# Attention sums on TensorE: both block additions as fp32 matmuls on the identity, head and token norms in transposed layout

**Profiler page.** The page is one execution under the profiler, slowest core; times in us unless marked ns, Lnnn a source line. Parts: engine busy times, 40 slices in busy tenths (PEclk is TensorE's granted clock), DMA queues, the critical chain, the costliest instruction groups (busy, mean ns, idle before and its releaser), DMA issues.

```text
span 123.2 us, 2015 instructions; the slowest of 8 cores (120.1 to 123.2 us)
## 1 busy us (share of the span) xinstructions
PE 96.3 (78%) x706; PEld 88.8 (72%) x706; DVE 83.0 (67%) x162; ACT 67.3 (55%) x181; POOL 67.2 (55%) x90
## 2 busy tenths in 40 slices
PE   5966299789608937964778989799999999999900
PEld 5942276769508936953667879799999999999900
DVE  0072299969999999979998997879945972100110
ACT  1225307997077216516689788688577533644320
POOL 4044069989996891587447658446643614521020
PEclk9999959999975699999999999999999999999995
DMA  1669971000000000000000000000000100100101
GB/s 62 121 146 320 274 264 72 6 0 0 0 0 3 0 3 0 5 0 3 0 0 0 0 5 0 0 0 0 5 0 0 43 5 5 43 0 0 48 0 48
DMA packets 3452, 4.56 MB, mean 37 GB/s; under 512 B 368, under 2 KB 2160, under 8 KB 3440
## 3 DMA queue, kind: packets, MB, share of 16 engines
q1 hardware_dynamic: 2864, 3.88, 10.4%
q10 hardware_dynamic: 576, 0.52, 1.8%
HBM read 3.88 MB, written 0.52 MB: 36 GB/s over the span
## 4 chain that ended last, share of the span: by engine, by line
PE 32%; DVE 10%; ACT 3%; POOL 3%; issue 3%; POOLq 1%; DVEq 0%; ACTq 0%
PE ffn_ps L965 7%; PE ffn_ps L963 7%; PE misc_ps L985 6%; PE qkv_ps L965 4%; PE qkv_ps L963 4%; DVE xn L774 2%; DVE attn_ps L729 2%; PE ffn_ps L939 2%; PE qkv_ps L939 1%; ACT attn_sq L574 1%; POOL arg_mid L404 1%; DVE gate_act L794 1%; POOL rstd_mid L410 1%; DVE gate_act L787 1%; PE misc_ps L845 1%
## 5 line engine op out<-in xcount | busy, mean ns | idle before, releaser
L841 PE MATMUL ffn_ps<-ident 128*128 128x128 f32 x138 | 20.3, 300 | 2.2 <-POOL ident L373 1.5
L841 PEld LDWEIGHTS ffn_ps<-ident 128*128 128x128 f32 x138 | 19.1, 214 | 3.1 <-POOL ident L373 1.5
L302 POOL TENSOR_TENSOR kv_prods<-qkv_sb 128x1024 f32<-128x1024 f32 x4 | 11.4, 2847 | 3.9 <-DVE qkv_sb L695 3.9
L610 ACT ACTIVATE h_act<-ffn_ps,columns_sb 128x256 f32<-128x256 f32 x21 | 9.9, 473 | 6.1 <-PE ffn_ps L965 6.0
L963 PE MATMUL ffn_ps<-gate_act_hi,h_hi 128*128 128x256 f32 x44 | 11.8, 295 | 0.0
L884 PE MATMUL attn_ps<-w_prods,ident 128*128 128x128 f32 x48 | 8.0, 321 | 4.5 <-DVE attn_u L743 4.5
L334 POOL TENSOR_TENSOR gate_act_lo<-gate_act,gate_act_hi 128x256 fp32r<-128x256 f32 x10 | 7.5, 754 | 7.0 <-ACT gate_act_hi L598 3.8
L334 POOL TENSOR_TENSOR h_act_lo<-h_act,h_act_hi 128x256 fp32r<-128x256 f32 x11 | 8.1, 741 | 5.8 <-DVE h_act_hi L799 4.1
L884 PEld LDWEIGHTS attn_ps<-w_prods,ident 128*128 128x128 f32 x48 | 7.4, 234 | 5.3 <-DVE attn_u L743 4.7
L965 PE MATMUL ffn_ps<-gate_act_lo,h_hi 128*128 128x256 f32 x44 | 11.2, 283 | 0.0
L963 PE MATMUL ffn_ps<-h_act_hi,h_hi 128*128 128x256 f32 x40 | 10.2, 284 | 0.0
(11 more groups left out here) (128 smaller groups left out, 303.3 us busy)
## 6 DMA issues: line engine op xcount, KB each, us to landing
h_full<-in_h_t SPq DMA_DIRECT2D x2, 1024.0 KB, 15.9
xs<-in_x ACTq DMA_DIRECT2D x4, 128.0 KB, 7.9
f_full<-in_f_t SPq DMA_DIRECT2D x1, 512.0 KB, 14.1
out<-x SPq DMA_DIRECT2D x4, 128.0 KB, 1.8
w_sb<-in_w SPq DMA_DIRECT2D x1, 320.0 KB, 12.0
wqk_sb<-in_wqk SPq DMA_DIRECT2D x1, 256.0 KB, 4.1
rows_sb<-in_rows SPq DMA_DIRECT2D x1, 134.0 KB, 8.8
columns_sb<-in_columns SPq DMA_DIRECT2D x1, 8.5 KB, 5.1
```

Of the source, the lines that this page charges most:

```text
L302: compute.tensor_tensor(kv_prods[:, t % KV_RING, :].rearrange("p (e d h) -> p e d h", d=HD, e=HD), k_ap, v_ap, ALU.mult).then_inc(kv_prods ...
L610: nc.scalar.activation(act_full[name][:, p % 2, j, :], ffn_bank(name, p, j), ACT.Gelu, scale=scale[:, j:j + 1]).then_inc(full_ready[name], 1)
L841: nc.tensor.matmul(ffn_ps[:, FFN_BANKS - 1, 0:PT], ident[:, :], ident[:, :], start=True, stop=True)
```

**Old kernel.**

| what | before |
|---|---|
| median of the timed runs | 124.14 us |
| lowest of the timed runs | 123.48 us |
| span of the profiled execution, slowest core (3) | 123.2 us |
| spans of the 8 cores in it | 120.1 to 123.2 us |
| busy: PE, DVE, ACT, POOL | 96.3, 83.0, 67.3, 67.2 us |
| share of the chain that ended last: PE, DVE | 32%, 10% |
| mean granted TensorE clock of core 3 | 0.948 |
| DMA moved | 4.56 MB |

**Computes.**

```python
x = x + layernorm(attn(layernorm(x)))          # attention over the heads of one token
x = x + layernorm(ffn(layernorm(x)))
# attn, for each token: 16 heads of 8 components
xn = rms(x, g1); Q, K, V = xn @ Wq.T, xn @ Wk.T, xn @ Wv.T
pQ, pK = elu(Q), elu(K)                         # halves 1 and 2 of the 8 components
kv1 = einsum('bshe,bshd->bsed', K1, V) * SCALE  # sum over the heads; kv2 with K2
w1 = einsum('bshe,bsed->bshd', Q1, kv1)         # w2 with Q2, kv2
attn = 0.8 * rms(w1 - lmb * w2, g2)             # over the 8 components of a head
attn = rms(attn, g3) + attn                     # over the token
out = gelu(attn @ W1.T) @ W2.T + attn
# ffn, 128 -> 512 -> 512 -> 512 -> 128, weights of -1, 0, 1 with scales
h = silu(lin(x, w1)) * lin(x, w2)
h = gelu(lin(h, h1)); h = gelu(lin(h, h2)); return lin(h, w3)
```

**Change tried.** Both sums over blocks of products go to TensorE for all 8 tiles. The 1,024 products of a tile are taken as 8 blocks of 128 columns; each block is the stationary side of an fp32 matmul, the identity moves, and the 8 results add up in PSUM, so that they come out transposed (`added_transposes`). For k and v a second matmul with a constant (`fold`) finishes the sum and brings it back to tokens on partitions, with the factor lambda in it. After the second sum everything stays transposed: squares, head and token means (matmuls on constant matrices), gains, and the MLP's input. The VectorE reductions, the transposes of `attn_3` and the separate lambda identity go. The LayerNorm and the gain are applied to x ahead of its transpose and at its copy instead of through a centred weight. The products have a buffer for each tile. PSUM is 8 banks with a fixed list of uses each. The fp32r weights are made by DMA from SBUF to SBUF instead of by ScalarE and VectorE. `keep_clock` (69 calls' worth of matmuls) gives way to 33 such matmuls. The last pair is normalised and stored by tile, its root taken on ScalarE. All engines' lists are new; loads are issued in another order.

```diff
-        W_SUMS_ON_DVE = (6, 7)
-        W_SUMS_ON_PE = [t for t in range(TILES) if t not in W_SUMS_ON_DVE]
+    KV_PRODUCTS_ON_POOL = (1, 3, 5, 7)
+    W_PRODUCTS_ON_POOL = (3, 5, 7)
+    IDLE_MATMULS = {
+        ("x_t", 0): 14, ("qk", 0): 3, ("x_t", 1): 1, ("qk", 1): 3, ("token", 3): 2, ("xn2_t", 0): 9,
+        ("f1", 0, 0): 1,
+    }
...
-            def kv_sums(t):
-                dve.wait_ge(kv_prods_ready[t], 1)
-                sums = nc.vector.tensor_reduce(kv_sb[:, t, :], kv_prods[:, t % KV_RING, :].rearrange("p (g h) -> p g h", h=H),
-                                               X_AXIS, ALU.add)
...
-                for e in range(HD):
-                    last = nc.tensor.matmul(tile_of(attn_ps, t), (ident if e < HALF else lam_ident)[:, :], parts[:, e, :],
-                                            start=(e == 0), stop=(e == HD - 1))
...
+            def added_transposes(to, source):
+
+                blocks = KV * H // PT
+                for b in range(blocks):
+                    last = nc.tensor.matmul(to, source[:, b * PT:(b + 1) * PT], ident[:, :],
+                                            start=(b == 0), stop=(b == blocks - 1))
+                return last
...
+            def kv_transposes(t):
+                to = take_bank("kv_t", t // PAIR) if t % PAIR == 0 else bank("kv_t", t // PAIR)
+                wait_kv_products(pe, t)
+                added_transposes(tile_of(to, t), prods[:, t, :]).then_inc(kv_t_ps, 1)
+
+            def kv_fold(p):
+                take_bank("kv", p)
+                if p == 0:
+                    pe.wait_ge(fold_ready, 2)
+                pe.wait_ge(kv_t_ready[p], 1)
+                for t in tiles(p):
+                    last = nc.tensor.matmul(kv_of(t), kv_t[:, token_columns(t)], fold[:, :], start=True, stop=True)
+                last.then_inc(kv_ps, 1)
+
+            def w_transposes(t):
+                to = take_bank("attn", t // PAIR) if t % PAIR == 0 else bank("attn", t // PAIR)
+                wait_w_products(pe, t)
+                added_transposes(tile_of(to, t), prods[:, t, :]).then_inc(attn_ps, 1)
+
+            def head_sums(p):
+                to = take_bank("head", p)
...
+                nc.tensor.matmul(to[:, 0:PTOK], head_ones[:, :], root_t[:, columns_of(p)], start=True, stop=True
+                                 ).then_inc(head_ps, 1)
...
+            for n in names:
+                sp.wait_ge(w_loaded[n], 16)
+                sp.dma_start(w_hi[n][:, :].bitcast(f32), w_full[n][:, :]).then_inc(w_hi_ready[n], 16)
...
+            transpose_x(0); qk(0); v(0); transpose_x(1); qk(1); v(1); kv_transposes(0); transpose_x(2)
+            kv_transposes(1); qk(2); v(2); kv_fold(0); kv_transposes(2); kv_transposes(3); w_transposes(0)
+            transpose_x(3); kv_transposes(4); qk(3); kv_transposes(5); kv_fold(1); v(3); kv_fold(2)
+            w_transposes(1); w_transposes(2); kv_transposes(6); head_sums(0); kv_transposes(7); w_transposes(3)
+            kv_fold(3); token_sums(0); head_sums(1); w_transposes(4); w_transposes(5); token_sums(1); mlp_up(0)
+            w_transposes(6); mlp_up(1); w_transposes(7); head_sums(2); mlp_down(0); head_sums(3); total_rests()
+            mlp_down(1); token_sums(2)
```

More of the change, by code:

```diff
@@ L134, in layer_program @@
         act_lo = {n: sb(n + "_act_lo", [PT, 2, NC, PTOK], f32r) for n in layers[:2]}
[L138 to L142, removed]
+        ps = ctx.enter_context(nc.psum_tensor("ps", [PT, BANKS, 512], f32))
         def each(name, n):
@@ L188, in layer_program @@
[L188 to L198, removed]
@@ new lines, in layer_program @@
+        neg_ready, exp_ready, elu_ready = sem("neg_ready"), sem("exp_ready"), sem("elu_ready")
+        v_copied = sem("v_copied")
+        kv_prods_by_pool, kv_prods_by_dve = sem("kv_prods_by_pool"), sem("kv_prods_by_dve")
+        kv_t_ps = sem("kv_t_ps")
+        kv_t_ready = each("kv_t_ready", PAIRS)
+        kv_ps = sem("kv_ps")
+        kv_copied = sem("kv_copied")
+        w_prods_by_pool, w_prods_by_dve = sem("w_prods_by_pool"), sem("w_prods_by_dve")
+        attn_ps = sem("attn_ps")
+        squares_ready = sem("squares_ready")
@@ L210, in layer_program @@
+        block_ps, x1_ready = sem("block_ps"), sem("x1_ready")
+        xn2_ready = each("xn2_ready", PAIRS)
         xn2_t_ps = sem("xn2_t_ps")
@@ L229, in columns_of @@
             return slice(p * PTOK, (p + 1) * PTOK)
[L232 to L242, removed]
@@ new lines, in wait_v_copy, with wait_kv_copy, bank, y_use @@
+        def wait_v_copy(engine, t):
+            if t in KV_PRODUCTS_ON_POOL:
+                engine.wait_ge(v_copied, KV_PRODUCTS_ON_POOL.index(t) + 1)
+        def wait_kv_copy(engine, t):
+            if t in W_PRODUCTS_ON_POOL:
+                engine.wait_ge(kv_copied, W_PRODUCTS_ON_POOL.index(t) + 1)
+        def bank(*use):
+            return ps[:, [b for b in range(BANKS) if use in BANK_USES[b]][0], :]
+        def y_use(t):
+            return ("y", t if t // PAIR == PAIRS - 1 else t - t % PAIR)
@@ new lines, in tile_of, with wait_bank_read @@
+        def tile_of(to, t):
+            return to[:, (t % PAIR) * E:(t % PAIR + 1) * E]
+        def wait_bank_read(pe, use):
+            uses = [u for u in BANK_USES if use in u][0]
+            if uses.index(use) == 0:
+                return
+            what, p, *j = uses[uses.index(use) - 1]
+            if what in ("x_t", "kv_t"):
+                pe.wait_ge(dict(x_t=x_t_ready, kv_t=kv_t_ready)[what][p], 1)
+            elif what == "v":
+                for t in tiles(p):
+                    wait_v_copy(pe, t)
+                    if t in KV_PRODUCTS_ON_DVE:
+                        wait_kv_products(pe, t)
+            elif what == "kv":
+                for t in tiles(p):
+                    wait_kv_copy(pe, t)
+                    if t in W_PRODUCTS_ON_DVE:
+                        wait_w_products(pe, t)
+            elif what == "rests":
+                pe.wait_ge(flag_ready, 1)
+            elif what == "y":
+                pe.wait_ge(out_ready, p // PAIR + 1 + p % PAIR)
+            elif j:
+                reader = dict(f1=silu_ready, f2=full_ready["gate"], h1=full_ready["h1"], h2=full_ready["h2"])[what]
+                pe.wait_ge(reader, NC * p + j[0] + 1)
+            else:
+                reader = dict(qk=elu_ready, attn=attn_2_ready, head=head_ln_ready, token=token_ln_ready,
+                              mlp=mlp_ready, block=x1_ready, xn2_t=xn2_lo_ready)[what]
+                pe.wait_ge(reader, p + 1)
@@ L324, in take_token_gains @@
-        def take_token_gains(engine, compute, p):
-            engine.wait_ge(attn_2_ready[p], 1)
-            engine.wait_ge(gains_ready, 2)
-            compute.tensor_tensor(attn_2g[:, pair(p), :], attn_2[:, pair(p), :],
-                                  token_gain[:, None, :].broadcast_to([PT, PAIR, E]), ALU.mult
-                                  ).then_inc(attn_2g_ready[p], 1)
+            engine.wait_ge(v_ps, p + 1)
+            if t in KV_PRODUCTS_ON_POOL:
+                wait_v_copy(engine, t)
+                v = v_sb[:, t, :]
+            else:
+                for other in tiles(p):
+                    wait_v_copy(engine, other)
+                v = tile_of(bank("v", p), t)
@@ new lines, in kv_of @@
+        def kv_of(t):
+            return bank("kv", t // PAIR)[:, (t % PAIR) * KV:(t % PAIR + 1) * KV]
+        def take_w_products(engine, compute, t):
+            p = t // PAIR
+            engine.wait_ge(kv_ps, p + 1)
+            if t in W_PRODUCTS_ON_POOL:
+                wait_kv_copy(engine, t)
+                kv = kv_sb[:, t, :]
+            else:
+                for other in tiles(p):
+                    wait_kv_copy(engine, other)
+                kv = kv_of(t)
+            q_ap = qk_sb[:, t, 0:E].rearrange("p (e h) -> p e h", e=HD)[:, :, :, None].broadcast_to([PT, HD, H, HD])
+            kv_ap = kv.rearrange("p (e d) -> p e d", d=HD)[:, :, None, :].broadcast_to([PT, HD, H, HD])
+            compute.tensor_tensor(prods[:, t, :].rearrange("p (e h d) -> p e h d", e=HD, h=H), q_ap, kv_ap, ALU.mult
+                                  ).then_inc(w_prods_by_pool if t in W_PRODUCTS_ON_POOL else w_prods_by_dve, 1)
@@ new lines, in take_tokens, with take_normalise_mid @@
+        def take_tokens(engine, compute, p):
+            engine.wait_ge(token_gain_ready[p], 1)
+            at = columns_of(p)
+            compute.tensor_tensor(attn_3t[:, at], attn_2t[:, at], root_t[:, at], ALU.mult
+                                  ).then_inc(attn_3t_ready[p], 1)
+        def take_normalise_mid(engine, compute, p):
+            engine.wait_ge(rstd_ready["mid"], p + 1)
+            for t in tiles(p):
+                last = compute.tensor_scalar(xn[:, t, :], x1[:, t, :], in_stats[:, t, 0:1],
+                                             ln_rstd["mid"][:, t:t + 1], ALU.subtract, ALU.mult)
+            last.then_inc(xn2_ready[p], 1)
@@ L565, in block_squares @@
                 for t in tiles(p):
```

(93 more changed lines are left out.)

817 lines of the change are left out of this document (380 added, 437 removed), and 21 rows, old and new, of tables (BANK_USES, FFN_USES).

**Forecast.** It took VectorE to bound the first half before and TensorE after; 9 us to the first useful matmuls, 90 us of TensorE work, 3 us lower clock, 8 us waits and 5 us end make 115 us, range 109 to 123.

**Outcome.** Run time went down by 5.5%.

The kernel after takes 116.67 us (median of 4 runs), the kernel before 124.02 us in the same series (4 runs, one of which took 500.9 us): a ratio of 0.9451 with a 95% interval of 0.939 to 0.9512, some 7.3 us less. Now and then an execution runs some per cent slower at a lower clock; the ratios leave such executions out, the medians in us do not. The profiled execution took 116.52 us; its slowest core, 1, has a span of 114.8 us at a mean granted TensorE clock of 0.989.

What follows compares the result with a forecast made beforehand.

Steps and rivals of the forecast that it cites:

- the loss to a low clock: Whole kernel: about 3 us lost because TensorE's clock is granted lower where it idles.
- The change takes the eight reductions from VectorE, so VectorE no longer bounds the first half; TensorE does.: First half: eight reductions, 9.7 us, leave VectorE; its attention work falls from some 48 to some 30 us.
- its rival: Attention: products reach TensorE no faster, FFN starts at 60 us, end near 128 us; slower by over 2% given 0.09.
- TensorE does: First half, up to about 60 us before: TensorE instead of VectorE sets the pace after the change.
- TensorE's work of 90 us: Whole kernel: needed TensorE work of about 90 us against 76 before, 51 kept and about 39 new or rewritten.
- The block sums: Attention on TensorE: the two sums of products as 128 fp32 matmuls, 256 records, 28.8 us.
- First matmul of use at 9 us: Kernel start: TensorE's first matmuls of use come at about 9 us.
- Waits of 8 us: TensorE: 8 us of waits while the first pairs fill and at the turn to the FFN.
- End of 5 us: Kernel end: 5 us after the last matmul, against 6 before.

**Why the prediction was right, and which of its steps missed.**

The forecast was 115 us, 109 to 123, faster; measured were 116.67 us. The sum held to 1.5%, but one step of its reasoning had only part of the reason, and part of the agreement is luck: the loss to a low clock came out smaller than set (3 us against nearly none), the work larger (90 against 93.5 us).

- **The main cause.** VectorE and GpSimd hand their products to TensorE sooner, because VectorE has one sum less to take and because its products no longer read two SBUF operands beside GpSimd's. From its first product of k and v to its last matmul a core took 100.8 us before and 96.1 us after (medians of the eight cores in the profiled executions), 4.7 us less. Each of the two was undone by itself. With VectorE's products reading v and the sums of k and v from SBUF again instead of from PSUM, the kernel took 125.2 us, 8.0 us more by the ratios: as slow as before the change. Nine more copies on ScalarE came with that edit, and their share of the 8.0 us isn't known. With the sum over the heads put back on VectorE and TensorE's clock held, it took 119.8 us, 3.1 us more, though some 16 us of needed work were off TensorE. The two prices can't be added: in the second run VectorE's second products read SBUF too, two of the five took 2.2 to 2.3 us, and GpSimd's products of k and v took 2.36 us at the least instead of 1.95, laid down in memory in the old order. Together they exceed the 4.7 us. The work that the change adds on TensorE may be what takes the difference back; that is argued, not shown.
- **A second part is the earlier start.** The first product of k and v starts at 11.7 us instead of 14.05 (medians of the eight cores), 2.35 us earlier. In the kernel before 100.4 to 100.9 us follow on it whether it starts at 12.6 or at 16.5 us, so what the first product gains, the last matmul gains. The new load order put into the kernel before moved it only to 13.45 us; what made the rest wasn't tried alone.
- **"The change takes the eight reductions from VectorE, so VectorE no longer bounds the first half; TensorE does."** The direction is right: on the slowest cores VectorE's busy time from 12 to 60 us fell from 42.9 to 27.6 us, and TensorE's rose from 33.7 to 47.2 of 48 us. But the drop was put down to work that leaves. A good part is work that stays and got shorter: products of 1.59 to 1.76 us on average became 1.22 us and elu 1.21 became 0.68 us, 5.7 us in all for eight products and four elu. GpSimd's products of k and v went from 2.85 to 1.95 us, of which 0.4 us is their new order in memory (2.34 us unhindered before). The prediction had no term for this; it carried GpSimd's 2.85 us only in its rival.
- **"TensorE does" bound the first half** was half true. Leaving out half of the block sums, 14.2 us of TensorE, gave 5.4 us; giving VectorE 9.7 us of reductions that nobody reads cost 3.2 us. Either engine's time costs about a third of itself there (0.38 and 0.33); neither bounds alone.
- **TensorE's work of 90 us** measured 93.5 us (104.5 busy less 11.0 of matmuls that compute nothing). The block sums, forecast at 28.8 us, took 30.4 us. The sum of the terms was still 115, the span 114.8 us: what the forecast was low, 1.7 us, is what that execution's own time (116.52 us) stands above its span, for which no term was set.
- **Start, waits, clock and end.** First matmul of use at 9 us: 8.5. Waits of 8 us: 1.9 us idle between 8.5 and 109.1 us, and 5.3 us of empty matmuls that fill gaps. Loss to a low clock of 3 us: nearly none, the clock was 0.989 since TensorE never idled long. End of 5 us: 5.7.
- **The rival, "products feed TensorE no faster, since GpSimd slows VectorE beside it, 128 us",** is near to what happens, at 125.2 us, when the products have two SBUF operands again. It did not come true because of a thing that the prediction had passed over: the change gives VectorE `bank("v", p)` and `kv_of(t)`, slices of PSUM, as operands. (The rival let the FFN start at 60 us as before; on the slowest core it had started at 64.2.)
- **What was not the cause, and what stays open.** The new load order and the fp32r weights by DMA, put into the kernel before, gave 123.15 us against 123.71: 0.6 us at most, not told from zero. The transposed norms, the second sum of the last two tiles, the gain applied to x ahead of the projections and the new order of the lists weren't tried alone.

The Trainium skill, page "SBUF — State Buffer", section "SBUF: two separate sides", says that VectorE and GpSimd share one pair of SBUF ports as an exclusive lock, held for a whole instruction, and that a VectorE operation with two SBUF inputs takes it against a GpSimd operation that reads SBUF. The trace agrees: products of 1.22 us on VectorE and 1.95 us on GpSimd came out at up to 2.98 and 3.00 us where both engines read only SBUF, and at 1.22 and 1.95 us with one of VectorE's operands in PSUM.

**What to carry to other kernels.**

When VectorE and GpSimd work side by side, look at where VectorE's two operands lie: if one was just made in PSUM, read it there rather than from a copy in SBUF, and compare the same instruction's length alone and beside a GpSimd one (2.8 against 1.2 us here). Matmuls that only add blocks are a fair price for a wide reduction when TensorE would otherwise idle, but count them at full: 256 records took 30.4 us. Compare two kernels' starts over all cores and not only on the slowest one: here the slowest core of one execution started its products 1.4 us behind the next. And a busy share falls as much by work that gets shorter as by work that leaves; per-instruction means tell which.
